# A selective-scan decoder block on one core: GpSimd's product with B in two instructions per scan unit

**Profiler page.** How to read it: one execution, slowest core, us unless ns; L and a number is a source line. 1 busy time by engine, 2 the same in 40 slices (tenths; PEclk the granted TensorE clock), 3 DMA queues, 4 the chain that set the end, 5 groups by cost and what they waited for, 6 DMA issues and landing times. The chain is left out here.

```text
span 2632.7 us, 38490 instructions
## 1 busy us (share of the span) xinstructions
PE 2441.3 (93%) x13312; PEld 1796.6 (68%) x13312; DVE 2344.6 (89%) x1876; ACT 1796.2 (68%) x3817; POOL 1850.8 (70%) x939
## 2 busy tenths in 40 slices
PE   5658579999999999999999999999999999988888
PEld 4435347777777777777777777777777777756777
DVE  0689999999999999999999999999999999999431
ACT  3666677778776867777786877777686877756231
POOL 3677788786877778786877878687777878666110
PEclk9878789999999999999999999999999999989999
DMA  3768565757666585756657575756658575645333
GB/s 116 215 182 247 162 204 168 215 180 203 190 189 211 159 246 168 219 179 196 203 171 228 160 230 172 211 184 198 196 178 238 171 214 172 198 143 156 108 111 102
DMA packets 252978, 486.47 MB, mean 185 GB/s; under 512 B 30448, under 2 KB 162288, under 8 KB 248688
## 3 DMA queue, kind: packets, MB, share of 16 engines
q1 hardware_dynamic: 252784, 484.02, 61.6%
HBM read 432.78 MB, written 51.12 MB: 184 GB/s over the span
## 5 line engine op out<-in xcount | busy, mean ns | idle before, releaser
L918 POOL TENSOR_TENSOR u<-dx,bcs 128x1024 f32<-128x1024 f32 x512 | 1251.4, 2458 | 146.0 <-DVE ah_ps L710 142.8
L710 DVE TENSOR_TENSOR_SCAN ah_ps<-ah_ps,u 128x1024 f32<-128x1024 f32 x512 | 1171.4, 2288 | 66.9 <-ACT ah_ps L479 54.3
L479 ACT ACTIVATE ah_ps<-delta,neg_a 128x256 f32<-128x256 f32 x2048 | 863.6, 470 | 466.4 <-DVE hc L701 454.4
L1013 PE MATMUL job_ps<-xs,ring 128*128 128x256 f32 x2816 | 661.6, 386 | 2.5 <-DVE xs L701 2.5
L701 DVE TENSOR_TENSOR hc<-ah_ps,bcs 128x1024 f32<-128x1024 f32 x512 | 621.6, 1214 | 7.4
L1013 PEld LDWEIGHTS job_ps<-xs,ring 128*128 128x128 f32 x2816 | 523.8, 190 | 134.0 <-issue 65.5
L1013 PE MATMUL job_ps<-rn,ring 128*128 128x256 f32 x2048 | 500.1, 394 | 13.4 <-issue 7.0
L1013 PEld LDWEIGHTS job_ps<-rn,ring 128*128 128x128 f32 x2048 | 388.8, 195 | 120.2 <-issue 62.6
L1113 PE MATMUL y_ps<-hc,pick 128*32 128x256 f32 x4096 | 346.4, 405 | 97.9 <-DVE hc L701 97.9
L1013 PE MATMUL job_ps<-h_sb,ring 128*128 128x256 f32 x1408 | 327.4, 384 | 1.0 <-DVE h_sb L704 1.0
L918 POOL TENSOR_TENSOR xc<-xc,taps 128x512 f32<-128x512 f32 x192 | 245.2, 1277 | 89.3 <-ACT xc L547 79.2
(11 more groups left out here) (91 smaller groups left out, 2291.8 us busy)
## 6 DMA issues: line engine op xcount, KB each, us to landing
ring<-ffn_d SPq DMA_DIRECT2D x224, 512.0 KB, 4.4
ring<-in_blocks SPq DMA_DIRECT2D x208, 512.0 KB, 5.5
dx<-dx_d SPq DMA_DIRECT2D x512, 128.0 KB, 3.8
delta<-delta_d SPq DMA_DIRECT2D x512, 127.5 KB, 4.0
bcs<-bc_d SPq DMA_DIRECT2D x64, 256.0 KB, 7.7
delta_d<-e_sb SPq DMA_DIRECT2D x16, 1024.0 KB, 6.5
dx_d<-v_sb SPq DMA_DIRECT2D x64, 256.0 KB, 3.7
ring<-ffn_d SPq DMA_DIRECT2D x32, 384.0 KB, 6.8
```

What stands on the lines that cost most here:

```text
L479: ins = nc.scalar.activation(ah_ps[k // 2 % 2][:, g], delta[:, e % 2, g], ACT.Exp, scale=neg_a[:, G * e + g, m:m + 1])
L710: nc.vector.tensor_tensor_scan(ah, ah, flat(u[:, v % DEEP]), 0.0, ALU.mult, ALU.add).then_inc(s["scan"], 1)
L918: nc.gpsimd.tensor_tensor(out_, a, b_, op).then_inc(s_out, 1)
L1013: return nc.tensor.matmul(to, lhs, rhs, start=(k == 0), stop=(k == n - 1))
```

**Old kernel.**

- median of 3 runs: 2636.3 us (2634.98 to 2641.34)
- profiled execution, its own time: 2634.49 us
- its span: 2632.7 us
- TensorE busy: 2441.3 us (93%)
- VectorE busy: 2344.6 us (89%)
- GpSimd busy: 1850.8 us (70%)
- ScalarE busy: 1796.2 us (68%)
- GpSimd's products with B (512): 1251.4 us
- VectorE's scans (512): 1171.4 us
- VectorE's products with C (512): 621.6 us

**Task.**

```python
def step(h, inp):                       # E = 1024 channels, N = 16 states, 256 steps
    d_l, b_l, c_l, x_l = inp
    h = jnp.exp(d_l[:, :, None] * A) * h + (d_l * x_l)[:, :, None] * b_l[:, None, :]
    y_l = jnp.einsum('ben,bn->be', h, c_l)
    return (h, y_l)
...
x = _layernorm(x + _L0_attn_ref(x, ...), axis=-1)
x = _layernorm(x + _L0_xattn_ref(16, 256, 512, ..., x, ctx_2048), axis=-1)
x = _layernorm(x + _L0_ffn_ref(x, ...), axis=-1)
```

**Patch.** In `times_b` the one `tensor_tensor` over all four groups becomes two, over groups 0 and 1 and over groups 2 and 3. The second alone signals the semaphore `u`, for which the scan waits. Nothing else is changed.

```diff
                 if at(b, UNITS, same_buffer(v)) > 0:
                     pool.wait_ge(s["scan"], at(b, UNITS, same_buffer(v)))
-                tt(u[:, v % DEEP], dx[:, e % 2], bcs[b % 2][:, m, 0:1].to_broadcast([P, G, L]), ALU.mult, s["u"])
+
+                half_g = [P, G // 2, L]
+                nc.gpsimd.tensor_tensor(u[:, v % DEEP, 0:2], dx[:, e % 2, 0:2],
+                                        bcs[b % 2][:, m, 0:1].to_broadcast(half_g), ALU.mult)
+                tt(u[:, v % DEEP, 2:4], dx[:, e % 2, 2:4], bcs[b % 2][:, m, 0:1].to_broadcast(half_g), ALU.mult, s["u"])
```

**Forecast.** TensorE was taken to bound the middle, VectorE only the 320 us at the edges. Saving 4 us there and about 1 us of TensorE's waits gave 2636.3 - 5 = 2631 us, range 2619 to 2642 us.

**Outcome.** The edit hardly moved the run time (+0.27%).

The changed kernel took 2643.26 us (median of 12 runs, 2638.84 to 2647.57) against 2636.12 us of the kernel before (12 runs): the ratio is 1.0027, 95% interval 1.0018 to 1.0035. It is slower by 7 us. The profiled execution of the changed kernel took 2640.42 us, its span is 2638.6 us.

The account below looks back on a forecast made before the run.

Parts of the forecast that it names:

- a unit costs GpSimd 0 to 0.1 us more: Product with B: a half costs about 1.2 to 1.28 us, adding up to 50 us in all on GpSimd, which has slack.
- halving the instruction halves the wait: VectorE's SBUF-only operations behind the split product with B: halving it saves some 25 us of VectorE time in 2,000 us.
- the excess, put at 75 us: Estimated waiting of all VectorE SBUF-only groups behind GpSimd in 2,000 us; about two thirds belongs to the split instruction.
- the group from which the forecast read the wait: A 128x512 VectorE operation takes 1,390 ns in one place, 669 ns in another; excess 26 x 0.72 = 19 us.
- TensorE sets the pace in the middle: From 400 to 900 us TensorE is busy 497.9 of 500 us, VectorE 485.2; most of the 25 us becomes VectorE idling.
- VectorE counts only at the edges: VectorE leads only in 320 us at the edges: 12 us of excess, two thirds of it 8 us, halved 4 us.
- TensorE's own wait for the product with C: TensorE's weight loads wait for VectorE's products with C 29.4 us from 400 to 2400 us; about 1 us saved.
- SBUF-only operations wait for a GpSimd instruction to end: VectorE's excess time on SBUF-only operations was read as waiting for a GpSimd instruction of about 2.46 us to end.
- The way to the other side that was named: Halves at 1.37 us, 0.28 us more per unit, some 70 edge units: 14 us lost, 2650 us; slower by over 0.3%: 0.12.

**Why the prediction was wrong.**

The forecast was 5 us less, 2631 us, in a range from 2619 to 2642 us; the changed kernel took 2643.3 us, 7 us more than before. The sign was wrong. (Of the chances given, the largest, 0.60, was on a change within 0.3%, and the ratio of 1.0027 lies there.)

The main cause: splitting GpSimd's product adds 0.14 us to each of 512 units (2.32 us from start to start when whole, 2.46 us as two halves). In stretches where GpSimd runs without a gap this piles up and moves its products against VectorE's SBUF operations, which then wait more than before: 112 us instead of 87.5 us from 400 to 2300 us. That time alone is enough: with the product whole and a memset ahead of it that takes nearly the same time (2.44 us from product to product) and for which VectorE does not wait, the kernel took 2645.6 us, 1.0029 of before (1.0017 to 1.0040), with the same 112 us of waits. And the split without the time does no harm: with each half cut by 22 of its 256 steps, so that a pair took 2.28 us, the kernel took 2634.4 us, 0.9986 of before (0.9977 to 0.9995).

Point by point:

- That a unit costs GpSimd 0 to 0.1 us more, which counts for nothing on an engine with slack: this is the step that failed and turned the sign. 0.14 us was measured, a small error by itself. But slack over the run, 70% busy, is not slack in the stretch: GpSimd ran over 25 us without a gap ahead of a norm's product on VectorE (the one that rewrites xs), and the time that piled up there moved GpSimd's next product from 0.4 us ahead of it to 0.33 us behind its start. Without the added time the outcome lay close to the forecast: 4 us less than before on the same chip, where 5 were forecast (the pair was then 0.04 us shorter than a whole product, so not all of it need be the split's).
- That halving the instruction halves the wait, 25 us for VectorE: this step was wrong, too. It takes the meeting to fall at any point of the instruction. Here every batch repeats the same order, so each operation meets the same point of the same instruction, batch after batch. Of the excess, put at 75 us with two thirds behind the product with B, 75 and 48 us were found, so these terms were right; but with the halves cut short, where GpSimd's times moved least, the 48 us shrank to 37 and not to 24, and in the changed kernel they grew to 75. Before, only the norm's product that rewrites xs waited longer than a half behind a product with B: 1.8 us once per batch, and 19.1 us of that group's time came back. The other meetings with a product with B cost 0.1 to 0.6 us each, nearly all of them, which a half cannot shorten. What was then lost at such points (24.6 us by the two scans that write pp_den behind that norm, 12.4 us by the product e_num x aa of the WKV part) was more. And the group from which the forecast read the wait, e_num x e_n, owes its 1.4 to 1.6 us in every second instance to another GpSimd instruction, which the change does not split: the product that writes rn (timeline before).

```profile
1266.98 2.35 POOL L918 TENSOR_TENSOR rn<-xa,rstd_a 128x1024 f32<-128x1024 f32 x1 [1.61 <-PE job_ps L1013]
...
1267.78 2.10 DVE L701 TENSOR_TENSOR e_num<-e_num,e_n 128x512 f32<-128x512 f32 x1
```

- That TensorE sets the pace in the middle, so that most of a change in VectorE's time is absorbed there: right. VectorE's waits grew by 24 us there, and TensorE fell behind by 3.4 and 5.3 us in two traces, between its 3,200th and 11,200th matmul. That VectorE counts only at the edges was wrong: this is the largest part of the changed kernel's 5.9 and 8.8 us. (With the split in 23 of 32 units it is the smaller part, 1.4 of 8.2 us.) TensorE has little slack there, so the few places where it does wait for VectorE or ScalarE become longer at once. None of them is TensorE's own wait for the product with C, whose 29.4 us the forecast took as the measure (they are 27.8 us after).
- That SBUF-only operations wait for a GpSimd instruction to end: right, the timeline shows it to 0.1 us.
- The way to the other side that was named, GpSimd late by its added time, was the right engine; it was placed at the edges with a scan that waits for its product. The scans hardly waited for it (11.9 us after, 12.1 us before); the added time acted through the shared access to SBUF. Its price does not follow from its own terms, either: 70 units at 0.28 us are 20 us, and the 14 us given come out only if the forecast gain of 5 us is taken off.

How VectorE's lateness reaches TensorE can be read where one step of each batch lies. Before (timeline, one batch):

```profile
1407.54 0.86 DVE L704 SCALAR_TENSOR_TENSOR xs<-job_ps,s_down,xs 128x256 f32<-128x256 f32 x2
...
1407.66 0.64 PE L1113 MATMUL y_ps<-hc,pick 128*32 128x256 f32 x8
...
1408.51 1.97 PE L1013 MATMUL job_ps<-rn,ring 128*128 128x256 f32 x8 [0.20 <-issue]
```

After:

```profile
1410.24 0.64 PE L1117 MATMUL y_ps<-hc,pick 128*32 128x256 f32 x8
...
1410.43 0.86 DVE L704 SCALAR_TENSOR_TENSOR xs<-job_ps,s_down,xs 128x256 f32<-128x256 f32 x2
...
1411.39 1.97 PE L1017 MATMUL job_ps<-rn,ring 128*128 128x256 f32 x8 [0.51 <-issue]
```

The matmuls with rn write the PSUM bank that VectorE's residual (the operation on xs above) has to read first, and begin 0.1 us after it ends, in both. Measured against TensorE's own y_ps matmuls the residual starts 0.12 us ahead of them before and 0.19 us behind them after, and TensorE idles 0.51 us instead of 0.20. The other step is the SiLU. ScalarE's exponentials wait for VectorE's product with C behind the norm; in the batch at 1330 us that product comes 0.43 us later after the norm's start than before, an idle 0.29 us of ScalarE behind it takes up part of this, and the SiLU and the first matmul that waits for it come 0.14 us later against the rest of TensorE's work.

What stays open: how much of the 7 us each of these waits brings (waits and time are not proportional: with the split in 9 of 32 units the waits were 103 us and the time 1.0003 of before, with the split in the other 23 they were 99 us and 1.0012), and the part of TensorE's clock near the end. Before the last 300 matmuls the changed kernel's lag had shrunk to 1.0 and 3.9 us in its two traces; there the clock fell in every late kernel and not in the others, and 4.5 us came back. The mean granted clock of the timed runs is the same in both kernels (0.9646 and 0.9652 after, 0.9645 before), so the loss is not one of clock over the run; why the clock falls at that place was not tried.

**What to carry to other kernels.**

Where two engines exclude each other for whole instructions in a schedule that repeats, the waits are set by where the instructions meet, so read each meeting in the timeline before halving an instruction: if the meetings stay where they are, a split shortens only the waits that are longer than a half, each by about a half, and leaves the shorter ones. Count what the split adds to the other engine in the stretch without gaps that lies ahead of each meeting, not over the run. A cheap test that tells instruction count from time is to add the time without the split, and to split with the time taken back.

**What the runs showed of the hardware.**

The two engines took turns: a VectorE operation that waited behind a GpSimd instruction ran before the next GpSimd instruction, even where that one was ready (1.27 us became 2.25 us behind xs; from 400 to 2300 us this held in all 98 such places before and in 120 of 121 after). So several SBUF-only operations in a row can each wait once, 1.0 us and 1.0 us behind two halves or 2.07 us behind one whole product. A scan with both inputs in SBUF waits like a product (0.66 us alone, 1.64 to 1.69 us behind a half, 2.72 us behind a whole product). GpSimd's memset of 0.19 us ran undisturbed beside an SBUF product.

GpSimd's halves show 1.27 us but follow each other after 1.23 us, and a pair after 2.46 us, not 2.55. The Trainium skill's page "Perfetto Trace Analysis", section "GPSIMD Engine Instruction", advises to time such instructions by start-to-start spacing; this trace agrees, with 0.14 us per unit by spacing where the durations would give 0.18 us.
